# Reordered product slots in decay attention, and reordered weight preparation at the start of two feed-forward stages

## The diff under test

In decay attention both A products of a block stand one gap earlier, and within a gap they come behind T, QT and KT instead of ahead of them. In the quantized feed-forward the first weights are loaded ahead of the first tokens; VectorE scales the first weights, makes their low part and scales the second weights ahead of all first-batch steps, and GpSimd instead of VectorE makes the low part of the second weights. In the expert stage the load of the hidden bias (2 MB, a broadcast) and the write of the blank rows (1 MB) move behind piece loads, and all sixteen pieces are issued ahead of the first tile fetches.

```diff
--- before.py
+++ after.py
@@ -713,7 +713,7 @@
             for n in range(3):
                 put(at + n, "tensor", ("S", g, c, n)); put(at + n + 1, "vector", ("M", g, c, n))
             for q in range(2):
-                put(at + 4 + q, "tensor", ("A", g, c, q))
+                put(at + 3 + q, "tensor", ("A", g, c, q))
             if c == 0:
                 put(at + 5, "scalar", ("HA", g, 0)); put(at + 5, "vector", ("LA", g, 0))
             else:
@@ -726,9 +726,9 @@
             put(at + 3, "vector", ("N", t)); put(at + 4, "sync", ("ST", t))
 
         S, ahead, order = {}, {}, {}
-        turn = {"A": -1, "T": 0, "QT": 0, "KT": 0, "KV2": 1, "IN": 1, "W": 2, "S": 3, "Q": 4, "KV": 4}
+        turn = {"T": 0, "QT": 0, "KT": 0, "A": 1, "KV2": 1, "IN": 1, "W": 2, "S": 3, "Q": 4, "KV": 4}
         for g in range(ROUND):
-            gaps[g, "tensor"] = sorted(gaps.get((g, "tensor"), []), key=lambda k: -2 if k[0] == "W" and k[2] else turn[k[0]])
+            gaps[g, "tensor"] = sorted(gaps.get((g, "tensor"), []), key=lambda k: -1 if k[0] == "W" and k[2] else turn[k[0]])
             gaps[g, "vector"] = sorted(gaps.get((g, "vector"), []), key=lambda k: k[0] != "F")
             gaps[g, "scalar"] = sorted(gaps.get((g, "scalar"), []), key=lambda k: k[0] != "HA")
         for eng in ENGINES:
@@ -1226,9 +1226,9 @@
                         hold(sp, *dve_s.at(i, "N", t))
                         sp.dma_start(x_out[bass.ds(index, 1), P * t:P * t + P, :].rearrange("o p d -> p (o d)"), outt[:, t % 2, :]).then_inc(stored[t % 2], 16)
 
-                load((0, 0), 0)
                 sp.dma_start(qi1[:, :, :], q1.rearrange("(k p) n -> p k n", p=P)).then_inc(first_in, 16)
                 sp.dma_start(sc1[:, :, :].rearrange("p k n -> p (k n)"), s1.rearrange("k n -> (k n)").partition_broadcast(P)).then_inc(first_in, 16)
+                load((0, 0), 0)
                 sp.dma_start(gb[:, :, :], gamma_beta).then_inc(bias_in, 16)
                 sp.dma_start(b1c[:, :], b1).then_inc(bias_in, 16)
                 sp.dma_start(b2r[:, :], b2.partition_broadcast(P)).then_inc(bias_in, 16)
@@ -1284,21 +1284,14 @@
             def _(dve):
                 dve_s.start(dve)
 
-                def first_weights():
-                    dve.wait_ge(first_in, 32)
-                    nc.vector.scalar_tensor_tensor(out=flat(sc1), in0=flat(qi1), scalar=-128.0, in1=flat(sc1), op0=ALU.add, op1=ALU.mult).then_inc(scaled, 1)
-
-                def first_low():
-                    dve.wait_ge(bias_in, 48)
-                    nc.vector.tensor_scalar(b2r[:, :], b2r[:, :], 0.5, None, ALU.mult).then_inc(bias_halved, 1)
-                    dve.wait_ge(hi_split, 1)
-                    nc.vector.tensor_tensor(flat(w1l), flat(sc1), flat(w1h).bitcast(F32), ALU.subtract).then_inc(first_split, 1)
-
-                def second_weights():
-                    dve.wait_ge(second_in, 32)
-                    nc.vector.scalar_tensor_tensor(out=flat(sc2), in0=flat(qi2), scalar=-128.0, in1=flat(sc2), op0=ALU.add, op1=ALU.mult).then_inc(scaled, 1)
-                    dve.wait_ge(hi_split, 2)
-                    nc.vector.tensor_tensor(flat(w2l), flat(sc2), flat(w2h).bitcast(F32), ALU.subtract).then_inc(second_split, 1)
+                dve.wait_ge(first_in, 32)
+                nc.vector.scalar_tensor_tensor(out=flat(sc1), in0=flat(qi1), scalar=-128.0, in1=flat(sc1), op0=ALU.add, op1=ALU.mult).then_inc(scaled, 1)
+                dve.wait_ge(bias_in, 48)
+                nc.vector.tensor_scalar(b2r[:, :], b2r[:, :], 0.5, None, ALU.mult).then_inc(bias_halved, 1)
+                dve.wait_ge(hi_split, 1)
+                nc.vector.tensor_tensor(flat(w1l), flat(sc1), flat(w1h).bitcast(F32), ALU.subtract).then_inc(first_split, 1)
+                dve.wait_ge(second_in, 32)
+                nc.vector.scalar_tensor_tensor(out=flat(sc2), in0=flat(qi2), scalar=-128.0, in1=flat(sc2), op0=ALU.add, op1=ALU.mult).then_inc(scaled, 1)
 
                 def steps(i, run):
                     for key in run:
@@ -1358,16 +1351,7 @@
                             op = nc.vector.tensor_scalar(outt[:, t % 2, :], r[:, t % 2, :], mv[:, t % 2, 0:1], rstd[:, t % 2, :], ALU.subtract, ALU.mult)
                         op.then_inc(dve_s.sem(key), 1)
 
-                kinds = lambda *which: [k for k in ahead["vector"] if k[0] in which]
-                steps(FIRST, kinds("BX", "GX"))
-                first_weights()
-                steps(FIRST, kinds("NX"))
-                first_low()
-                steps(FIRST, kinds("HT", "XH", "XL", "XB"))
-                second_weights()
-                with dve.Fori(0, BATCH - 1) as i:
-                    steps((i, 0), dve_o)
-                steps((BATCH - 1, 0), [k for k in dve_o if not is_ahead(k)])
+                turns(dve, steps, ahead["vector"], dve_o)
 
             @block.scalar
             def _(act):
@@ -1412,7 +1396,13 @@
                             op = nc.gpsimd.tensor_tensor(rstd[:, t % 2, :], vare[:, t % 2, :], const["minus_half"][:, :], ALU.pow)
                         op.then_inc(pool_s.sem(key), 1)
 
-                turns(pool, steps, ahead["gpsimd"], pool_o)
+                steps(FIRST, ahead["gpsimd"])
+
+                hold(pool, hi_split, 2)
+                nc.gpsimd.tensor_tensor(flat(w2l), flat(sc2), flat(w2h).bitcast(F32), ALU.subtract).then_inc(second_split, 1)
+                with pool.Fori(0, BATCH - 1) as i:
+                    steps((i, 0), pool_o)
+                steps((BATCH - 1, 0), [k for k in pool_o if not is_ahead(k)])
 
 
 
@@ -2102,19 +2092,20 @@
                     hold(sp, lo_split, c - RAW + 1)
                     sp.dma_start(*piece_load(w, raw, e, n)).then_inc(staged[c % RAW], 16)
 
-                sp.dma_start(bias_h[:, :, :], w["biases"][:, 0:F].partition_broadcast(P)).then_inc(bias_in, 16)
+                for c in range(RAW, RAW + 4):
+                    stage(c)
                 hold(sp, small_in, 16 * 6)
                 sp.dma_start(by_expert[E_ * ROOM:E_ * ROOM + E_ * P, :].rearrange("(e p) n -> p e n", p=P), w["blank"][1].bitcast(F32)).then_inc(bias_in, 16)
                 hold(sp, bias_split, 2)
                 for r, part in enumerate((hi_b, lo_b)):
                     sp.dma_start(bias_parts[r], part.bitcast(F32)).then_inc(parts_out, 16)
-                for c in range(RAW, RAW + 4):
+                for c in range(RAW + 4, len(pieces)):
                     stage(c)
-                hold(sp, parts_out, 32)
-                hold(sp, cleared, 1)
-                sp.dma_start(bias_y[0:2, :, :].bitcast(F32), bias_parts).then_inc(bias_in, 16)
-                for c in range(RAW + 4, RAW + 6):
-                    stage(c)
+                    if c == RAW + 7:
+                        hold(sp, parts_out, 32)
+                        hold(sp, cleared, 1)
+                        sp.dma_start(bias_y[0:2, :, :].bitcast(F32), bias_parts).then_inc(bias_in, 16)
+                        sp.dma_start(bias_h[:, :, :], w["biases"][:, 0:F].partition_broadcast(P)).then_inc(bias_in, 16)
                 hold(sp, tails_in, 16 * E_)
                 hold(sp, table_step, TABLE)
                 hold(sp, bias_in, 48)
@@ -2128,8 +2119,6 @@
 
                 for n in range(U):
                     fetch(0, n)
-                for c in range(RAW + 6, len(pieces)):
-                    stage(c)
                 hold(sp, lo_split, len(pieces))
                 for b in range(RAW):
                     sp.dma_start(x_part(b).rearrange("p (t d) -> p t d", d=D), x_in[b].rearrange("(t p) d -> p t d", p=P)).then_inc(staged[b], 16)
```

## What the kernel has to compute

```python
x = _layernorm(x + _L0_attn_ref(x, ...), axis=-1)   # softmax attention, 16 heads, 4 KV heads
x = _layernorm(x + _L0_ffn_ref(x, ...), axis=-1)    # quantized feed-forward, below
x = _layernorm(x + _L1_attn_ref(x, ...), axis=-1)   # lightning attention with decay, below
x = _layernorm(x + _L1_ffn_ref(x, ...), axis=-1)    # latent attention, then 8 experts, top 2
```

```python
# _L0_ffn_ref, F = 1024
h = (x - mu) * jax.lax.rsqrt(var + EPS) * ln_gamma + ln_beta
w1 = _dequant(fc1_q, fc1_scales, G)            # (q - 128) * scale
y = jax.nn.silu(h.reshape(-1, H) @ w1 + fc1_bias)
w2 = _dequant(fc2_q, fc2_scales, G)
return residual + 0.5 * (y @ w2 + fc2_bias).reshape(residual.shape)

# _lightning_attn, one step of the scan
scores = jnp.einsum('bhtd,bhsd->bhts', qi, ki) * mask
o = jnp.einsum('bhts,bhsd->bhtd', scores, vi) + jnp.einsum('bhtd,bhde->bhte', qi * q_dec, kv)
kv = blk_dec * kv + jnp.einsum('bhtd,bhte->bhde', ki * k_dec, vi)

# experts of _L1_ffn_ref, combine holds the weights of the top 2 of 8
h1 = jax.nn.gelu(jnp.einsum('bsd,edf->ebsf', mla_out, w1) + b1[:, None, None, :], approximate=False)
h2 = jnp.einsum('ebsf,efd->ebsd', h1, w2) + b2[:, None, None, :]
return hs + 0.3 * jnp.einsum('bse,ebsd->bsd', combine, h2)
```

## The kernel as it stood

| | |
|---|---|
| median of 3 runs | 3231.1 us (3226.75 to 3231.17) |
| the profiled execution | 3231.17 us, span 3229.4 us |
| PE (TensorE) busy | 2767.0 us, 86% |
| DVE (VectorE) busy | 1985.2 us, 61% |
| ACT (ScalarE) busy | 1299.3 us, 40% |
| POOL (GpSimd) busy | 1068.6 us, 33% |
| granted TensorE clock, mean | 0.942 |
| decay stage, 1500 to 2000 us | PE 459.87, DVE 288.61, ACT 104.34, POOL 269.49 us busy, clock 0.97 |
| start of the expert stage, 2855 to 2925 us | PE 20.79, DVE 36.27, ACT 23.36 us busy, clock 0.60, 216 GB/s |

### One profiled run, no edit

One profiled execution on the slowest core, in us unless ns is written; L12 is line 12 of the kernel. 1 busy time (PEld: TensorE's weight loads), 2 busy tenths in 40 slices (PEclk: granted clock), 3 DMA queues, 4 the chain that ended last, 5 costly groups with the idle time before them and its releaser, 6 DMA issues. The chain is left out here.

```text
span 3229.4 us, 62896 instructions
## 1 busy us (share of the span) xinstructions
PE 2767.0 (86%) x17098; PEld 1956.6 (61%) x17099; DVE 1985.2 (61%) x3659; ACT 1299.3 (40%) x2735; POOL 1068.6 (33%) x1446
## 2 busy tenths in 40 slices
PE   6998989999898978877999999969999999809992
PEld 4666666666675647765666666644555555408992
DVE  3656666565666658864555555557777777546664
ACT  2554554545454532212222222215555555424443
POOL 4333343434334311115555555510111111122225
PEclk8999999999999989999999999979999999959996
DMA  2111011111101121112111110022222222052225
GB/s 64 34 31 41 28 38 41 27 38 27 44 24 38 34 80 33 39 70 72 33 32 32 32 32 26 26 67 75 70 65 63 64 64 64 18 172 87 72 74 199
DMA packets 146409, 175.43 MB, mean 54 GB/s; under 512 B 21130, under 2 KB 109730, under 8 KB 145570
## 3 DMA queue, kind: packets, MB, share of 16 engines
q1 hardware_dynamic: 135076, 149.89, 15.9%
q0 software_dynamic: 6912, 18.96, 1.6%
q10 hardware_dynamic: 4224, 4.19, 0.4%
HBM read 90.83 MB, written 37.06 MB: 40 GB/s over the span
## 5 line engine op out<-in xcount | busy, mean ns | idle before, releaser
L560 ACT ACTIVATE soft_probs<-soft_ps_s,soft_mx 128x512 f32<-128x512 f32 x512 | 347.8, 685 | 395.1 <-DVE soft_mx L479 370.4
L479 DVE TENSOR_REDUCE soft_mx<-soft_ps_s 128x1 f32<-128x512 f32 x512 | 329.4, 685 | 236.7 <-PE soft_ps_s L389 224.1
L1817 DVE TENSOR_REDUCE mla_mx<-mla_ps_s 128x1 f32<-128x512 f32 x512 | 334.9, 686 | 133.7 <-PE mla_ps_s L1670 133.2
L1928 ACT ACTIVATE mla_pt<-mla_ps_t 128x512 f32<-128x512 f32 x512 | 289.9, 596 | 265.2 <-PE mla_ps_t L1682 263.1
L389 PE MATMUL soft_ps_s<-soft_ks,soft_qs 128*128 128x512 f32 x1024 | 309.8, 422 | 13.9 <-ACT soft_probs L560 13.9
L398 PE MATMUL soft_ps_p<-ident,soft_probs 128*128 128x128 f32 x2048 | 266.4, 273 | 12.0 <-DVE soft_mx L479 8.5
L398 PEld LDWEIGHTS soft_ps_p<-ident,soft_probs 128*128 128x128 f32 x2048 | 236.7, 141 | 46.7 <-DVE soft_mx L479 10.6
L489 DVE COPY soft_pt<-soft_ps_p 128x512 f32<-128x512 f32 x256 | 175.6, 686 | 138.7 <-PE soft_ps_p L398 134.0
L389 PEld LDWEIGHTS soft_ps_s<-soft_ks,soft_qs 128*128 128x128 f32 x1024 | 171.2, 190 | 147.9 <-issue 59.0
L407 PE MATMUL soft_ps_a<-soft_pt,soft_v 128*64 128x512 f32 x1024 | 251.2, 612 | 0.0
L1670 PE MATMUL mla_ps_s<-mla_stack,mla_pad 128*128 128x512 f32 x512 | 239.4, 474 | 8.8 <-DMA mla_pad<-mla_stack 5.9
(11 more groups left out here) (359 smaller groups left out, 6577.9 us busy)
## 6 DMA issues: line engine op xcount, KB each, us to landing
soft_rrep<-inverse SPq DMA_DIRECT2D x128, 128.0 KB, 2.9
mla_pad<-mla_stack SPq DMA_DIRECT2D x256, 64.0 KB, 2.0
moe_xt<-by_expert SPq DMA_DIRECT2D x72, 129.0 KB, 2.0
soft_ks<-soft_ks SPq DMA_DIRECT2D x64, 128.0 KB, 2.3
decay_ks<-decay_ks SPq DMA_DIRECT2D x64, 128.0 KB, 2.4
raw<-in_L_ffn_w SPq DMA_DIRECT2D x16, 512.0 KB, 5.4
mla_stack<-mla_yh SPq DMA_DIRECT2D x128, 64.0 KB, 2.1
soft_xc<-in_L_attn_x SPq DMA_DIRECT2D x8, 512.0 KB, 4.3
```

Source lines behind the costliest of these rows:

```text
L479: op = vv.tensor_reduce(out=mx[:, h, t:t + 1], in_=ps_s[:, s_bank(4 * h + t), :], axis=AX.X, op=ALU.max, negate=True)
L560: op = nc.scalar.activation(probs[:, h % 2, t, :], ps_s[:, s_bank(4 * h + t), :], ACT.Exp, bias=mx[:, h, t:t + 1], scale=1.0, accum_out=rs ...
L1817: op = vv.tensor_reduce(out=mx[:, a, t, s:s + 1], in_=ps_s[:, (16 * a + 4 * t + s) % S_BANKS, :], axis=AX.X, op=ALU.max, negate=True)
L1928: op = nc.scalar.activation(pt[:, t % 2, s, :], ps_t[:, s % 2, :], ACT.Exp, scale=KPH ** -0.5)
```

## Measured

Slower: a run takes 1.0% more time than it did.

The change made the kernel slower: 3263.1 us (median of 4, 3260.0 to 3267.2) against 3231.0 us, ratio 1.0101, 95% interval 1.0088 to 1.0114. That is +32.1 us; forecast was +11 us, range 3226 to 3261 us.

What follows compares the result with a forecast made beforehand. The prediction took each of three stages to be bound by something else, with TensorE close to full in decay attention. Terms 5 + 8 - 2 = +11 us on 3231.1 us gave 3242 us, range 3226 to 3261 us.

Steps and rivals of the forecast that it cites:

- Moving the A products costs about 8 us: Decay attention: A products one gap earlier lengthen TensorE's waits for masks, +12 us, less some of W's 9.5; net +8 us.
- half as many waits again and slightly longer ones: Decay attention: TensorE's 29 waits of about 1 us for VectorE's masked scores grow in number and length, +12 us.
- What W gave back: Decay attention: some of the 9.5 us that W waits for atl goes away, since A and its split come earlier.
- Standing behind the transposes is part of the harm: Decay attention: A products, one gap earlier and behind the transposes, leave two of three S one A less ahead; within +12 us.
- The feed-forward's first batch comes later, net 5 us: Quantized feed-forward start: first H near 1222 instead of 1214.88, some of 7 to 8 us given back; net +5 us.
- GpSimd's share: Quantized feed-forward start: w2l, 2.29 us on VectorE, moves to idle GpSimd at 5 us, not in the way.
- The expert stage starts 2 us earlier: Expert stage start: pieces first save up to 7 us, bias and blank write add some 8 us of transfers; net -2 us.
- The faster case: Whole kernel: VectorE on time in decay (-9.5), pieces landing 5 us sooner, feed-forward +5, gives 3222 us; chance of faster 0.12.

## Afterwards

### Why the prediction was wrong

**The main cause.** The change moved the A products (weights times values) of decay attention one gap earlier in TensorE's order. That alone made the kernel 40.3 us slower (3271.1 against 3230.8 us), more than the whole change's 32 us. Before, an A product ran on a mask that was already there and kept TensorE busy for 0.80 us ahead of a score product that had to wait for a newer mask of VectorE. One gap earlier it wants that newer mask itself, and there is one product less in front of the wait. TensorE's waits for masks went from 4.0 us in four waits per batch to 9.3 us in eight. Of the 5.6 us by which a batch grew, 5.3 us are these waits; 1.3 us are busy time at a lower clock, and the output projection waited 1.0 us less.

**Moving the A products costs about 8 us: right in direction and mechanism, the term was mis-sized.** The prediction wanted half as many waits again and slightly longer ones, +12 us, less what W (the output projection) stops waiting for its input. The sum was short by its own words: half again of the 29.3 us is +14.6 us before any wait is longer. The count was right, 29 to 43 over the stage, but the waits became 1.3 instead of 1.0 us long, and their sum went from 29.3 to 57.0 us, +27.7 and not +12. In the batch laid side by side, each wait that grew did so by 0.8 to 1.2 us, and the 0.80 us of an A product could have been read before; how many waits would grow could not be read from the list of waits, since two of the four that grew had been covered whole and showed no wait at all. What W gave back was 7.5 us (9.5 to 2.0 us), and a wait of the transposes for GpSimd took 4.2 us more (11.4 to 15.6 us). The stage came out 20.4 us longer in the two traces, and with the decay part alone the kernel was 23.1 us slower.

**Standing behind the transposes is part of the harm: wrong.** The prediction named the earlier gap and the later place within the gap in one breath, as if both took work away from in front of a wait. With the order within the gaps alone changed the kernel became 13.6 us faster (3217.3 against 3230.8 us). Nearly all of this comes from one product: with only the A product at the head of each batch moved behind the transposes the kernel took 3217.1 us against 3230.2 us. In the kernel before, TensorE waited 2.12 us for a mask at the head of a batch, and in the 4 us behind that wait the granted clock was 0.59, partly at the 1.2 GHz level, where two score matmuls take 1.22 us instead of 0.73. With the A product in the middle of that idle time the wait is 1.12 us and the clock stays at 1.00, the 2.4 GHz level. The Trainium skill, TensorE: Matmul & The Clock Gate, section HAM oscillation — how this bites in real kernels, describes the same course, a wait in each turn of a loop that sends the array to half rate for the next burst of matmuls. Here the trace agrees, 0.59 behind the wait of 2.12 us in the kernel before, though the waits on that page are for a DMA and longer, 3 to 5 us. So the two edits in decay attention work against each other, +40.3 and -13.6 us alone, and the prediction priced neither the second nor the clock. Beside the earlier gap the order still saved 17.2 us (3271.1 to 3253.9 us), but not at this place: the wait at the head stays 2.12 us with both edits, and the clock still falls behind it in four of six batches. What shrank there is the waits for masks, from eight to six per batch (9.3 to 8.1 us), and the busy time, by 1.3 us per batch; why those two waits go was not tested by itself.

**The feed-forward's first batch comes later, net 5 us: right in direction, less than half in size.** The prediction had the first product of the quantized feed-forward (H) near 1222 us of the timeline; it came at 1229.50, and before the change at 1214.88. Two things were left out, 6.8 of the 7.5 us that it came later than forecast. VectorE stood 2.59 us for the second scales to arrive before it could scale the second weights, with the first tokens waiting behind. And GpSimd's share was called not in the way: its low part of the second weights took 4.50 us, much as estimated, but just then one of VectorE's four normalizations of 0.4 us took 4.58 us. With that work back on VectorE the four took 1.38 instead of 5.55 us and the first H came 3.9 us earlier (1225.64 against 1229.54). The Trainium skill, GPSIMD Engine Reference, section 1. Specifications, has GpSimd share its SBUF interfaces with VectorE, and VectorE instructions in a 2-port mode among those that contend. The trace agrees in so far as the one instruction was held about as long as GpSimd's whole operation; no run here shows in which mode it ran. Of the 14.6 us about 3 were given back over the stage (11.6 us in the two traces), as the prediction thought (2 to 3 us), though the later batches of this stage vary by up to 4 us from trace to trace with the same code. The part alone cost 11.7 us.

**The expert stage starts 2 us earlier: right as far as the traces tell.** The stretch from its first transfer to its first product took 51.4 instead of 53.0 us in the two traces. The weight pieces no longer stand behind the tile fetches, but the median landing of a piece rose from 5.4 to 8.1 us with the bias and the blank rows in the same stretch. This part was not run by itself, so neither its size nor the reason for the slower landing is shown. Six other kernels with the old order of this stage took 53.9 to 55.4 us for it; against them the one trace with the new order gains 2.5 to 3.9 us.

**Sum.** Decay attention 23.1 and feed-forward 11.7 us, each measured alone, less 1.6 us at the experts: 33.2 us, and the whole change measured 32.1 us. The first two terms are known to some 5 us each, so part of this close agreement is luck. The steps that failed are the two sizes, +8 for decay attention where +23.1 was measured and +5 for the feed-forward where +11.7 was measured, and the order within a gap, counted as harm where it saved 13.6 us by itself. The faster case that the prediction worked out, 3222 us, also lay below its own range of 3226 to 3261 us.

### What to carry to other kernels

When each engine runs its work in a fixed order, work whose inputs are ready is worth its full length just ahead of a wait; moved to where it wants the awaited input itself, it costs about that length at each wait it no longer covers (here 0.80 us of work, and waits longer by 0.8 to 1.2 us), so count the waits it stands in front of and multiply. When two edits of an order come together, price each by itself and then beside the other, and look at the head of the loop first: one product put into a 2.12 us wait there gave 13 us over eight batches, more than half of it through the clock. Before a side engine takes over an operation, see what the other one does in those microseconds, even if no data passes between them.

### What the runs showed of the hardware

One 128x256 normalization of VectorE, 0.41 us by the median, lasted 4.58 us while GpSimd worked 4.50 us on a 128x2048 subtraction; the row of all its 32 executions after the change, min, median and max in ns:

```profile
L1310 DVE TENSOR_SCALAR ffn_xn<-ffn_xc,ffn_mvx,ffn_rstdx x32: 401/408/4580, 1218.8 to 1416.4; 128x256 f32<-128x256 f32 x32
```

With GpSimd's subtraction moved to VectorE, none of the 32 took longer than 0.42 us.

And a wait of 2.12 us between matmuls was followed by a granted clock of 0.59 over 4 us, in a loop whose mean clock is 0.98; TensorE had worked 1.30 us of the 4.08 us before. Length alone does not tell it: with the A products one gap earlier and nothing else changed, a wait of 2.13 us behind denser work (2.0 of 4.1 us) left the clock at 1.00.
